# A four-layer graph network on one core: edge attention summed in source order, the dense attention stage dissolved into other stages

### Which function is being tuned?

```python
    def _L2_gnn_ref(node_attr, edge_index, edge_attr, ...):
        N, E, HID, KEY, EDGE, H = (100000, 25000, 64, 64, 16, 4)
        row, col = (edge_index[0], edge_index[1])
        h_keys, h_queries, h_values = ...
        W_k = ssp(edge_attr @ wk1_w + wk1_b) @ wk2_w + wk2_b
        keys_j = W_k[:, None, :] * h_keys[col] @ wkl_w + wkl_b
        qk = jnp.sum(queries_i * keys_j, -1) / jnp.sqrt(jnp.float32(DK))
        seg_max = jax.ops.segment_max(qk, row, num_segments=N)
        ex = jnp.exp(qk - seg_max[row])
        seg_sum = jax.ops.segment_sum(ex, row, num_segments=N)
        alpha = ex / (seg_sum[row] + 1e-16)
        W_v = ssp(edge_attr @ wv1_w + wv1_b) @ wv2_w + wv2_b
        msg_j = W_v[:, None, :] * h_values[col] @ wvl_w + wvl_b
        aggr = jax.ops.segment_sum(alpha[:, :, None] * msg_j, row, num_segments=N).reshape(N, HID)
        out = node_attr @ cen_w + cen_b + aggr
        out = ssp(out) @ out_w + out_b
        mu = jnp.mean(out, -1, keepdims=True)
        var = jnp.var(out, -1, keepdims=True)
        return (out - mu) / jnp.sqrt(var + 1e-05) * ln_g + ln_b
    ...
    x = _layernorm(x + _L0_gnn_ref(...), axis=-1)
    x = _layernorm(x + _L1_gnn_ref(...), axis=-1)
    x = _layernorm(x + _L2_gnn_ref(x, edge_index, edge_attr_16, ...), axis=-1)
    x = _layernorm(x + _L3_gnn_ref(...), axis=-1)
```

### Which lines change?

The network that sorts by destination becomes a class, MergeNetwork, and spread_mean runs it a second time to bring the edges into the order of their source nodes. The per-block search for first edges goes away. A class LoneRows computes the third layer for rows as if no edge began at them (no attention sums): spread_mean does so for the 98 chunks of the node table, edge_terms for the 49 chunks of the rows of runs. edge_terms, in destination order, computes values and logits of each edge and stores them with the source row as 134 floats. source_sums gathers these in source order, in pairs of which one is picked, takes running maximum, sum and weighted sum by scans over the 512 edges of a block, finishes the third layer for each edge's row, and scatters the rows of the last edge of each source over the lone ones. attention_sums, dense_attention, the table of states and its initial fill go away. The diff, cut to its core:

```diff
...
+class MergeNetwork:
...
+    def compare(self, dve, bufs, done, sem, width, mirrored):
...
+        v.tensor_tensor(ends[1][0], ends[0][0], ends[0][1], ALU.min)
+        v.tensor_tensor(ends[1][1], ends[0][0], ends[0][1], ALU.max).then_inc(sem, 1)
+        dve.wait_ge(sem, done + 1)
+        return done + 1
+
+    def sort(self, dve):
+
+        on_line, on_cross = 0, 0
+        for k in range(1, self.COLS + 1):
+            for j in reversed(range(k)):
+                on_line = self.compare(dve, self.line, on_line, self.swept, 1 << j, j == k - 1 and j > 0)
+        for r in range(self.ROWS):
+            at = self.line[on_line % 2]
+            self.nc.vector.tensor_scalar(at[:], at[:], self.flip[:, r:r + 1], None, ALU.mult).then_inc(self.flipped, 1)
+            dve.wait_ge(self.laid, r + 1)
+            for j in reversed(range(r + 1)):
+                on_cross = self.compare(dve, self.cross, on_cross, self.swept_rows, 1 << j, False)
+            dve.wait_ge(self.back_laid, r + 1)
+            for j in reversed(range(self.COLS)):
+                on_line = self.compare(dve, self.line, on_line, self.swept, 1 << j, False)
+
...
 def spread_mean(nc, a, st):
...
+            def step(t):
+                lone.move(pool, t.ahead(1))
+                scatter(t.ahead(EARLY))
+
...
-            def step(n, i, s, first, last):
-                steps.turn(n)
-                mlp.vector_before(dve, i, s, first)
-                dve.wait_ge(turned, n + 1)
-                for q in range(G):
-                    w = (q + 1) * P
-                    ins = nc.vector.tensor_scalar(match[:, q, 0:w], key_t[s][:, 0:w], keys[s][:, q:q + 1], None,
-                                                  ALU.is_equal)
-                ins.then_inc(matched, 1)
-                dve.wait_ge(matched, n + 1)
-                ld.find(steps, match, spare[s], (st["src_put"][:, bass.ds(n * G, G)],))
-                steps.end()
-                mlp.vector(dve, i, s, first)
-                if not last:
-                    stage(n + 2, s)
-
...
+            def step(t):
+                lone.sum_first(dve, t)
+                lone.soften(dve, t.ahead(2))
+                lone.norm(dve, t)
+                lone.add(dve, t.ahead(1))
+                if t.inside(BLOCKS):
+                    mlp.vector_before(dve, t.i, t.s, t.fresh(2))
+                    mlp.vector(dve, t.i, t.s, t.fresh(2))
+                lone.sum_second(dve, t)
...
+            def step(t):
+                lone.root_second(act, t.ahead(-1))
+                lone.root_first(act, t)
+                lone.finish(act, t.ahead(-1))
+                if t.inside(BLOCKS):
+                    mlp.scalar(act, t.i, t.s, t.fresh(2))
+                lone.log_part(act, t.ahead(3))
+                lone.square_second(act, t)
+                lone.square_first(act, t.ahead(1))
+                lone.copy(act, t.ahead(5))
...
+class LoneRows:
...
+    def finish(self, act, t):
...
+            act.wait_ge(self.stored[t.slot(2)], 16 * t.use(2))
+        for r in range(R):
+            ins = self.nc.scalar.activation(self.out[t.slot(2)][:, r, :], self.y[t.slot(2)][:, r, :], ACT.Copy,
...
+    def add(self, dve, t):
...
+        self.nc.vector.tensor_tensor(v[:], product_rows(self.out_b[t.slot(len(self.out_b))]),
+                                     over_rows(rows[:, st["B_OUT"], :]), ALU.add).then_inc(self.added, 1)
...
+        self.nc.vector.tensor_tensor(self.weighed[t.slot(2)][:], v[:], over_rows(rows[:, st["B_LNG"], :]), ALU.mult
+                                     ).then_inc(self.weighing, 1)
...
+    def norm(self, dve, t):
...
+        dve.wait_ge(self.weighing, t.n + 1)
...
+            dve.wait_ge(self.finished, t.n - 1)
+        self.nc.vector.tensor_tensor(y[:], weighed[:], self.res[t.slot(2)][:], ALU.add).then_inc(self.res_used, 1)
+        dve.wait_ge(self.res_used, t.n + 1)
...
+def edge_terms(nc, st):
...
+                    pool.wait_ge(stored[s], 16 * t.use(2))
+                    hold(pool, ph.passed)
+                nc.gpsimd.tensor_tensor(term[s][:, :, SOURCE:SOURCE + D], ends[s][:, :, D:P],
+                                        over_tiles(rows[:, st["B_LNB"], :]), ALU.add).then_inc(sourced, 1)
+
+            def step(t):
+                far_rows(t.ahead(2))
+                put_source(t.ahead(1))
+                if t.s % 2 == 1:
+                    lone.move(pool, t.halved().ahead(1))
...
+            def spread_near(t):
...
+                before = 0.0 if t.fresh(1) else ends_t[1 - s][0:D, 0:1]
+                nc.vector.tensor_tensor_scan(ends_t[s][0:D, ::-1], same[s][0:D, ::-1], ends_b[s][0:D, ::-1], before,
...
+                steps.then(nc.vector.tensor_tensor(heads(prod[:]), heads(qkv[:, :, D + H:2 * D + H]),
+                                                   over_heads(kv[:, :, 0:EF]), ALU.mult))
+                steps.then(nc.vector.tensor_tensor(prod[:], prod[:], qkv[:, :, 0:D], ALU.mult))
+                steps.then(nc.vector.reduce_sum(logit[:], heads(prod[:]), AX_X))
+                nc.vector.tensor_tensor(term[s][:, :, LOGIT:LOGIT + H], logit[:], qkv[:, :, D:D + H], ALU.add)
+                nc.vector.tensor_tensor(heads(term[s][:, :, 0:D]), heads(qkv[:, :, 2 * D + H:QW]),
                                         over_heads(kv[:, :, EF:2 * EF]), ALU.mult).then_inc(qkv_used, 1)
...
-                        ins = nc.vector.tensor_tensor_reduce(junk[h % 2][:, q, :], logit_t[h % 2][:],
-                                                             away[s][:, q, :], 1.0, -2.0 * BIG, ALU.subtract,
-                                                             ALU.max, top[s][:, q, h:h + 1])
-                    ins.then_inc(head_max, 1)
...
-            def step(n, i, s, first, last):
-                find_max(n, s, (2,))
-                if there(n + 1, BLOCKS):
-                    spread_near(*ahead(n, i, s, 1))
-                find_max(n, s, (3,))
-                pay(n, s)
-                if there(n + 1, BLOCKS):
-                    front(n + 1)
-                    find_max(n + 1, 1 - s, (0, 1))
-                update(n, i, s, first)
...
+            def step(t):
+                c = t.halved()
+                spread_near(t.ahead(1))
+                if t.s % 2 == 0:
+                    lone.sum_first(dve, c)
+                    front(t)
+                    lone.norm(dve, c)
+                else:
+                    lone.sum_second(dve, c)
+                    lone.add(dve, c.ahead(1))
+                    front(t)
+                    lone.soften(dve, c.ahead(2))
+
...
+            def step(t):
+                c = t.halved()
+                copy_qkv(t)
+                if t.s % 2 == 0:
+                    lone.root_second(act, c.ahead(-1))
+                    lone.root_first(act, c)
+                copy_far(t.ahead(1))
+                label(t)
+                index(t.ahead(3))
+                if t.s % 2 == 0:
+                    lone.finish(act, c.ahead(-1))
+                    lone.square_second(act, c)
+                else:
+                    lone.log_part(act, c.ahead(2))
+                    lone.square_first(act, c.ahead(1))
+                    lone.copy(act, c.ahead(3))
...
+def source_sums(nc, st):
...
+                    pool.wait_ge(kept, t.n - 1)
+                gather_rows(nc, [(two[s][:, q, :], q) for q in range(G)],
+                            st["att_rows"].rearrange("(r two) w -> r (two w)", two=2), pair_i[s], gathered[s], ph.passed)
...
+            def step(t):
+                pairs_of(t.ahead(4))
+                scatter(t.ahead(-1))
...
-                hd = agg[s][:, :, 0:H * HW].rearrange("p r (h c) -> p r h c", c=HW)
-                steps_a.then(nc.vector.tensor_scalar(recip[:], hd[:, :, :, DH], 1e-16, None, ALU.add))
-                steps_a.then(nc.vector.reciprocal(recip[:], recip[:]))
-                nc.vector.tensor_tensor(x[s][:, :, D - 1], hd[:, :, 0, DH], recip[:, :, 0], ALU.mult).then_inc(marked, 1)
-                nc.vector.tensor_tensor(heads(shares[s][:]), hd[:, :, :, 0:DH], per_head(recip[:]), ALU.mult
...
+                dve.wait_ge(marked, t.n * 2 + 2)
+                hold(dve, ph.passed)
+                nc.vector.copy_predicated(two[s][:, :, 0:TERM],
+                                          second[s][:].bitcast(I32).unsqueeze(2).broadcast_to([P, G, TERM]),
+                                          two[s][:, :, TERM:2 * TERM]).then_inc(picked, 1)
...
+                if not t.fresh(1):
+                    nc.vector.tensor_copy(tops[s][0:H, 0:1], before)
+                nc.vector.tensor_tensor_scan(tops[s][0:H, 1:BLOCK + 1], apart[s][:], logit_b[0:H, :],
...
+                nc.vector.tensor_tensor(rise[0:D, :], rise[0:D, :], turn_b[t.slot(2)][0:D, :], ALU.mult
+                                        ).then_inc(paid, 1)
...
+                before = 0.0 if t.fresh(1) else run[1 - s][:, BLOCK - 1:BLOCK]
```

(213 more changed lines are left out.)

1507 lines of the change are left out of this document (793 added, 714 removed).

### What did one profiled run look like?

How to read it: one execution, slowest core, us unless ns; L and a number is a source line. 1 busy time by engine, 2 the same in 40 slices (tenths; PEclk the granted TensorE clock), 3 DMA queues, 4 the chain that set the end, 5 groups by cost and what they waited for, 6 DMA issues and landing times. The chain is left out here.

```text
span 8688.5 us, 119556 instructions
## 1 busy us (share of the span) xinstructions
PE 4787.9 (55%) x21227; PEld 3697.6 (43%) x21227; DVE 6138.5 (71%) x14246; ACT 3655.7 (42%) x9712; POOL 4949.5 (57%) x4875
## 2 busy tenths in 40 slices
PE   1002777754456666667767777666666577732222
PEld 0001555543334444446666666633333355532222
DVE  5114888878866678878888888789999866643333
ACT  0002666642222246654444444378888644411110
POOL 0774777757766655546666666611111255567777
PEclk9999888775556655556666666688888777755555
DMA  5122444432234444431111111133333355532222
GB/s 239 23 24 61 148 145 148 142 111 50 44 80 103 102 100 108 107 80 38 38 38 38 38 39 38 33 134 129 133 131 129 123 170 169 169 90 61 59 57 55
DMA packets 869814, 808.92 MB, mean 93 GB/s; under 512 B 487694, under 2 KB 592455, under 8 KB 864796
## 3 DMA queue, kind: packets, MB, share of 16 engines
q1 hardware_dynamic: 719230, 662.63, 24.6%
q0 software_dynamic: 150528, 145.71, 8.7%
HBM read 503.70 MB, written 312.05 MB: 94 GB/s over the span
## 5 line engine op out<-in xcount | busy, mean ns | idle before, releaser
L2512 DVE CUSTOM_DVE_ANT_0 att_junk<-bank,att_away 128x512 f32<-128x512 f32 x1568 | 978.0, 683 | 118.1 <-PE bank L2692 105.2
L2794 POOL TENSOR_TENSOR da_res<-da_res,rows 128x512 f32<-128x512 f32 x148 | 187.8, 1269 | 1042.8 <-DMA da_res<-x_tab 1042.8
L942 PE MATMUL bank<-att_payload,att_match 128*128 128x68 f32 x3136 | 603.5, 374 | 199.9 <-issue 100.0
L942 PEld LDWEIGHTS bank<-att_payload,att_match 128*128 128x128 f32 x3136 | 591.6, 290 | 241.5 <-issue 241.5
L2451 POOL DMA_INDIRECT attn_tab<-att_new,att_put_i x392 | 391.5, 999 | 392.8 <-DVE att_new L2549 300.6
L991 POOL DMA_INDIRECT sa_ends<-x_tab,sa_src_i x392 | 402.1, 1026 | 374.0 <-ACT sa_src_i L3166 277.3
L991 POOL DMA_INDIRECT gb_ends<-h_tab,gb_src_i x392 | 416.7, 1063 | 315.6 <-ACT gb_src_i L983 207.7
L991 POOL DMA_INDIRECT ga_ends<-x_tab,ga_src_i x392 | 423.3, 1080 | 210.3 <-issue 106.6
L991 POOL DMA_INDIRECT ka_two<-pairs,ka_pair_i x392 | 371.2, 947 | 281.7 <-ACT ka_pair_i L632 157.4
L3512 PE MATMUL bank<-ident,sb_pay 128*65 128x128 f32 x392 | 109.4, 433 | 741.8 <-DVE sb_pay L3399 741.8
L1563 POOL DMA_INDIRECT x_tab<-mb_run,mb_put_i x392 | 412.0, 1051 | 147.0 <-issue 97.2
(11 more groups left out here) (502 smaller groups left out, 16468.8 us busy)
## 6 DMA issues: line engine op xcount, KB each, us to landing
da_agg<-attn_tab SPq DMA_DIRECT2D x148, 288.0 KB, 3.0
attn_tab<-ka_attn_start SPq DMA_DIRECT2D x36, 1152.0 KB
da_x<-x_tab SPq DMA_DIRECT2D x148, 256.0 KB, 2.7
da_res<-x_tab SPq DMA_DIRECT2D x148, 256.0 KB
x_tab<-da_out SPq DMA_DIRECT2D x148, 256.0 KB
x_tab<-ma_wide SPq DMA_DIRECT2D x98, 264.0 KB
ma_xn<-in_x SPq DMA_DIRECT2D x98, 256.0 KB
h_tab<-ma_h_out SPq DMA_DIRECT2D x98, 256.0 KB
```

The source lines that it names most:

```text
L942: ins = self.nc.tensor.matmul(bank[:, u * w:(u + 1) * w], self.match[s][:, t, u * P:(u + 1) * P], self.payload[s][:, t, :], start=(t == 0) ...
L2512: ins = nc.vector.tensor_tensor_reduce(junk[h % 2][:, q, :], logit_t[h % 2][:], away[s][:, q, :], 1.0, -2.0 * BIG, ALU.subtract, ALU.max, ...
L2794: nc.gpsimd.tensor_tensor(res[s][:], res[s][:], over_rows(rows[:, st["B_LNB"], :]), ALU.add).then_inc(res_moved, 1)
```

### How fast was the old version?

| | before |
|---|---|
| time, median of 3 runs | 8691.53 us (8691.39 to 8692.21) |
| the profiled execution | 8690.57 us, span 8688.5 us |
| VectorE (DVE) busy | 6138.5 us, 71% |
| GpSimd (POOL) busy | 4949.5 us, 57% |
| TensorE (PE) busy | 4787.9 us, 55% |
| ScalarE (ACT) busy | 3655.7 us, 42% |
| memory read and written | 503.70 MB and 312.05 MB |

### What happened to the run time?

Faster: a run takes 4.0% less time than it did.

The kernel after the change takes 8347.01 us (median of 4 runs, 8344.78 to 8353.43) against 8691.87 us before: a ratio of 0.9604 with a 95% interval of 0.9587 to 0.962, or 345 us less. The forecast was 8010 us with a range from 7850 to 8180 us, about twice that gain, and the measured time lies above the range.

The account below looks back on a forecast made before the run. VectorE was taken to bound the old dense stage and source_sums and edge_terms, ScalarE the lone rows. spread_mean 930, edge_terms 690 and source_sums 1270 us make 2890 against 3571 us, 680 less: 8010 us, range 7850 to 8180 us.

Parts of the forecast that it names:

- The forecast that the change makes the kernel faster: Whole kernel: faster with chance 0.96, same 0.01, slower 0.03.
- the waits in one block of source_sums: In source_sums: VectorE's 10 us and 3 us of waits make 13 us a block; their adding up was the main doubt.
- four waits for ScalarE: In each source_sums step VectorE waits for logits copied, reciprocal, root and softplus, estimated at 3 us together.
- the estimated 13 us: One block of source_sums, 1270 us for the stage.
- the second network: In spread_mean: a second merge network of 136 compares with turns, compare halves 0.42 us each, about 165 us.
- a step of lone rows and edge network: In spread_mean: 98 steps limited by ScalarE, 7.8 us a step, 765 us.
- 7.0 us a block: In edge_terms: VectorE 6.1 us a block, with waits 7.0 us; 690 us for the stage.
- The prediction's slower case: New stages with the chain between engines not overlapped at all: 3795 us for them, kernel 8915 us; slower had chance 0.03.
- forecast gain of 680 us: Whole kernel: new stages total 2890 us against 3571 us for the three replaced stages.

### Why the prediction missed the size: TensorE on the path of source_sums

**The main cause of the gain.** The forecast that the change makes the kernel faster was right: the stages that go away cost more than those that replace them. The attention over edges and its dense stage together took 3045 us; the two stages that replace them take 2274 us, 772 us less. The second merge network and the lone rows put 424 us onto the stage of the first layer, and the other stages changed by 11 us. What is left of these terms is the 337 us between the two profiled spans; the medians differ by 345 us.

**The step that failed: the waits in one block of source_sums, which left TensorE out.** The prediction made a block 13 us: 10 us of VectorE's work and 3 us for four waits for ScalarE (logits copied, reciprocal, root, softplus), in all 1270 us. The stage took 1500 us, 15.0 us a block. VectorE's work was 9.1 us a block (893 us in 98 blocks), slightly less than forecast. The four waits came to 5.2 us, of which the wait for the softplus alone was 2.8 us. What the prediction put at nothing is TensorE's work ahead of that softplus: three products of 512 float32 columns take 5.8 us in the block that was read, at a granted clock of 0.50 of full speed, the lower of its two levels, 1.2 GHz. They need the scan of the maxima, and the join, whose result the softplus takes, stands behind them in TensorE's program. So it starts 1.9 us after its operand is ready, and the softplus and the next scan wait for it.

**The main cause, by runs.** With one of the three products left out the kernel took 162 us less, and the block 13.3 us; with two left out it was the same, 163 us less. With all of them kept but issued behind the join and behind the transposes for the next step, their exponentials one step later, it took 136 us less and 13.6 us a block. This last order moved the transposes too and shows by itself only that the order costs; that it is the products that cost is shown by the runs that left them out. So the cause is that these products stand ahead of the join, and about 160 of the missing 230 us are its price. The rest is 0.3 us a block above the estimate, some 30 us, and some 40 us in which the stage fills and empties, which the prediction did not count. That the block without the delay is near the estimated 13 us is in part luck: VectorE's work was too high by 0.9 us, and the four waits, with one product left out, were still 3.6 us, with 0.4 us of waits of VectorE for its own results that the estimate did not count.

The page "PSUM — Partial Sum Buffer" of the Trainium skill, section "Engine vs sequencer instructions", says that matmuls start and complete in program order. The trace agrees: the join's operand was complete at 5812.3 us and the join started at 5814.2 us, when the last of the three products ended.

**Not a question of how full TensorE is.** With one operation of ScalarE taken out of the softplus (0.63 us) and TensorE's work unchanged, the kernel took 66 us less, 0.67 us a block. An engine that is 73% busy can still stand in a loop in which nobody is full. After the reordering it was 85% busy, at a lower granted clock (0.50 in place of 0.57), and the step shorter.

**spread_mean: 45 us more than forecast.** The prediction had 165 us for the second network and 7.8 us for a step of lone rows and edge network, 379 us more than before in all. The step was 8.0 us (98 in 790 us), with ScalarE busy 91% of the time, and VectorE 89%. The compares of the second network took 138 us, the same as those of the first, but then VectorE waited 48.9 us for one small transfer. With that wait the network took 205 us, without it some 156 us. In SyncE's program the transfer stands behind loads whose buffers come free only as the scatters go. With 8 blocks of scatters fewer ahead of it, the wait was 1.3 us and the kernel took 42 us less.

**edge_terms: 83 us more than forecast, cause open.** The prediction took 7.0 us a block; it was 7.9. VectorE worked 6.6 us of it, 0.5 us over the estimate, TensorE waited for the gathers to land (79 us of 600), and GpSimd for the store of earlier terms before it could write the next (71 us of 600). Neither wait was put to a test. In this stage VectorE's operations with two inputs in SBUF last 436 to 590 ns where they took 418 to 429 ns before, beside GpSimd's additions. With one of GpSimd's two additions moved to ScalarE the time did not change, 0.9608 of the kernel before against 0.9604, and another operation grew. So this is not shown to be the cause.

**The sum.** From the forecast gain of 680 us go 230 us for source_sums, 83 us for edge_terms and 45 us for spread_mean; 25 us come back, since the old attention stage began earlier than the stretch that was read. What is left, 347 us, less some 10 us in the untouched stages, is the 337 us between the two spans.

**The prediction's slower case** was a kernel in which nothing overlaps: 17 us a block in source_sums, 11 us a step in spread_mean and 9 us a block in edge_terms. Measured were 15.0, 8.0 and 7.9 us, so in source_sums and edge_terms the stages fell about halfway between forecast and that case.

### What carries over to other kernels?

For a stage with several engines in a ring, write down for one block the start of each operation on every engine, TensorE's too, and follow each loop from one block to the next; the longest loop is the step, even if no engine is full. An instruction that feeds the critical loop should not be queued behind work that another step needs later: here the same operations in another order gave back 136 us. The same holds for SyncE: a small transfer that everybody waits for must not stand behind loads that wait for buffers; 8 fewer such loads ahead of it gave back 42 us.

### What did the runs show of the hardware that was not expected?

A product with 4 rows of weights and 512 float32 columns takes as long as one with 65 or 128 rows: 2.07, 2.08 and 1.97 us at a granted clock of 0.50. The few rows of the first one save nothing.

VectorE's operations with two inputs in SBUF get longer beside GpSimd's elementwise additions. An operation of 16 elements a lane, 175 ns on average in the attention stage before, took up to 1560 ns in edge_terms and 343 ns on average in 600 us of it. The page "SBUF — State Buffer" of the Trainium skill, section "Who interferes with whom", says that a VectorE instruction with two inputs in SBUF contends with a GpSimd instruction that reads SBUF, since its second input comes through the interface that both share. The trace agrees in kind: with GpSimd's addition to the gathered rows moved to ScalarE, two of the operations came back from 590 and 517 to 426 and 425 ns. But one that had been near its normal time grew from 436 to 873 ns on average, and up to 1.9 us, where GpSimd's other addition runs beside it.
